# Transposes ahead of the first high pass, the f32 copy on ScalarE, and a new order of the tail's queues

### What does this kernel compute?

```python
mod = (_silu(c) @ wmod).reshape(4, 6, 1, -1)          # sa, ca, ga, sb, cb, gb
h = _layernorm(x) * (1 + ca) + sa
# attention part, a minGRU (HID 128, EXP 512)
x_in, x_skip = silu(h @ W1 + b1), silu(h @ W2 + b2)
z, h_tilde = sigmoid(x_in @ Wz + bz), x_in @ Wh + bh
hs[t] = (1 - z[t]) * hs[t-1] + z[t] * h_tilde[t]       # associative scan over the tokens
x = x + ga * ((x_skip + hs) @ Wo + bo)
# ffn part, experts by block of tokens
h = _layernorm(x) * (1 + cb) + sb
x_attn = _layernorm(h, g, b) @ attn_w + attn_b + h
y = gelu(x_attn @ w1[e] + b1[e]) @ w2[e] + b2[e]
x = x + gb * gelu(y @ next_w + next_b)
```

### What does the change do?

At the front both transposes stand ahead of the first high pass, and ScalarE makes the f32 copy xm of both pairs right after each xm_hi. The low pass does its four low-weight matmuls first and then the four with xm_lo. The small product for next_bias moves from the tail to the hidden products of the first half, in a free stretch of bank 3. In the tail the last part's down products get bank 7 instead of bank 0, and the queues of TensorE, VectorE, ScalarE and GpSimd are ordered anew, with the statistics and the modulation of the last two tiles earlier.

```diff
--- before.py
+++ after.py
@@ -110,7 +110,7 @@
         up_bank = ([bank[j][:, 0:SLOT] for j in range(J)],
                    [bank[4 + j // 2][:, (j % 2) * P:(j % 2 + 1) * P] for j in range(J)],
                    [bank[i][:, 0:P] for i in (7, 2, 3, 6)])
-        down_bank = (bank[0], bank[4], bank[0])
+        down_bank = (bank[0], bank[4], bank[7])
         folded_bank = (bank[5], bank[7])
         next_bank = (bank[1], bank[5], bank[1])
 
@@ -364,10 +364,10 @@
             mixed_low(1, 3)
             rsqrt(3, 0, PARTS[0])
             rsqrt(2, 1, PARTS[1])
+            rsqrt(2, 2, PARTS[2])
             biased(1)
-            rsqrt(2, 2, PARTS[2])
+            biased(2)
             rsqrt(3, 1, PARTS[1])
-            biased(2)
             rsqrt(3, 2, PARTS[2])
         @block.scalar
         def _(act):
@@ -388,6 +388,11 @@
                 act.wait_ge(s_n1T_psum, k + 1)
                 nc.scalar.activation(xm_hi[:, turn_cols(k)], turned1_bank[k], ACT.Identity, scale=scale1[:],
                                      bias=shift1[:]).then_inc(s_xm_hi, 1)
+
+            def turned1_full(k):
+                act.wait_ge(s_n1T_psum, k + 1)
+                nc.scalar.activation(xm[:, turn_cols(k)], turned1_bank[k], ACT.Identity, scale=scale1[:],
+                                     bias=shift1[:]).then_inc(s_xm, 1)
 
             def front_planes():
                 for j in range(J):
@@ -474,6 +479,7 @@
             act.wait_ge(s_mod1, 2)
             for k in range(2):
                 turned1_high(k)
+                turned1_full(k)
             front_planes()
             split_hi("w2")
             hidden_weight_high()
@@ -508,17 +514,15 @@
             attended_high(0)
             turned2(1)
             folded_weight(1)
+            turned2(2)
             last_residual1()
             expanded(0, range(2))
-            turned2(2)
-            expanded(0, (2,))
             attended_high(1)
-            expanded(0, (3,))
-            expanded(1, (0,))
+            expanded(0, range(2, J))
             attended_high(2)
-            expanded(1, range(1, 4))
+            expanded(1)
+            expanded(2)
             next_gelu(0)
-            expanded(2)
             next_gelu(1)
             next_gelu(2)
             act.wait_ge(s_out, len(PARTS))
@@ -581,6 +585,7 @@
 
             def turned1_low(k):
                 at = turn_cols(k)
+                dve.wait_ge(s_xm_hi, k + 1)
                 dve.wait_ge(s_xm, k + 1)
                 nc.vector.tensor_tensor(xm_lo[:, at], xm[:, at], xm_hi[:, at], ALU.subtract).then_inc(s_xm_lo, 1)
 
@@ -693,7 +698,7 @@
             def next_bias_column():
 
                 dve.wait_ge(s_next_bias_psum, 1)
-                nc.vector.tensor_scalar(next_bias[:], bank[3][:, 0:POSTS], cols[:, C_NB:C_NB + 1], None, ALU.add
+                nc.vector.tensor_scalar(next_bias[:], bank[3][:, D:D + POSTS], cols[:, C_NB:C_NB + 1], None, ALU.add
                                         ).then_inc(s_next_bias, 1)
 
             def mixed_low(p, j):
@@ -746,10 +751,8 @@
             normalised1(0)
             normalised1(1)
             dve.wait_ge(s_mod1, 2)
-            turned1_full(0)
             turned1_low(0)
             split_lo("w1")
-            turned1_full(1)
             turned1_low(1)
             split_lo("wz", blocks=range(1))
             front_low(0)
@@ -781,6 +784,7 @@
             dve.wait_ge(s_bias, 2)
             driven(0, 0)
             scanned(0, 0)
+            next_bias_column()
             dve.wait_ge(s_wa_mean, 1)
             nc.vector.tensor_tensor(raw["wa"][:, 0], raw["wa"][:, 0], bank[3][:, 0:D], ALU.subtract).then_inc(s_wa_ready, 1)
             for j in range(1, J):
@@ -835,31 +839,30 @@
             driven(3, 3)
             for j in range(2, 4):
                 scanned(3, j)
-            residual1(1)
             for j in range(2, 4):
                 summed(2, j)
+            residual1(1)
             stats2(1)
             moments2(1)
             variance2(1)
+            stats2(2)
             centred2(1)
-            next_bias_column()
+            moments2(2)
+            variance2(2)
+            modulated2(1)
             attended(0)
-            stats2(2)
-            modulated2(1)
-            moments2(2)
+            centred2(2)
+            modulated2(2)
             stats3(1)
-            variance2(2)
-            centred2(2)
+            stats3(2)
             moments3(1)
+            moments3(2)
+            variance3(1)
+            variance3(2)
             attended_low(0)
-            variance3(1)
-            modulated2(2)
-            stats3(2)
             attended(1)
-            moments3(2)
-            variance3(2)
+            attended(2)
             attended_low(1)
-            attended(2)
             attended_low(2)
             residual2(0)
             residual2(1)
@@ -900,8 +903,8 @@
                 pe.wait_ge(s_w_lo["w1"], 1)
                 for j in range(J):
                     nc.tensor.matmul(bank[j][:], w_lo["w1"][:, 0, plane(j)], xm_hi[:, at], start=False, stop=False)
-                    if j == 0:
-                        pe.wait_ge(s_xm_lo, 2)
+                pe.wait_ge(s_xm_lo, 2)
+                for j in range(J):
                     nc.tensor.matmul(bank[j][:], w_hi["w1"][:, 0, plane(j)], xm_lo[:, at], start=False, stop=True
                                      ).then_inc(s_xin_psum, 1)
 
@@ -927,6 +930,8 @@
                 pe.wait_ge(s_skip, J)
                 nc.tensor.matmul(bank[3][:, 0:D], mean_weights[:], raw["wa"][:, 0], start=True, stop=True
                                  ).then_inc(s_wa_mean, 1)
+                nc.tensor.matmul(bank[3][:, D:D + POSTS], raw["wn"][:, 0], cols[:, C_EB2:C_EB2 + POSTS], start=True, stop=True
+                                 ).then_inc(s_next_bias_psum, 1)
 
             def gate_front(i):
                 pe.wait_ge(s_w_lo["wz"], i + 1)
@@ -950,6 +955,7 @@
                     if j == 2:
                         mean_of_attention()
                     if j == 3:
+                        pe.wait_ge(s_next_bias, 1)
                         pe.wait_ge(s_wa_ready, 2)
                     for i in range(J):
                         if j == 0:
@@ -1079,8 +1085,6 @@
                         pe.wait_ge(s_folded, expert(p) + 1)
                         if p == 1:
                             pe.wait_ge(s_up[p], 2)
-                        elif p == LAST:
-                            pe.wait_ge(s_g, 1)
                     pe.wait_ge(s_up[p], j + 1)
                     mm = nc.tensor.matmul(down_bank[p][:, 0:width(p)], folded[expert(p)][:, j], up[:, j, part_cols(p)],
                                           start=j == 0, stop=j == J - 1)
@@ -1098,13 +1102,6 @@
                     at = SLOT + (i - PARTS[p].start) * P
                     nc.tensor.transpose(next_bank[p][:, at:at + P], x1[:, i], ident[:])
 
-            def next_bias_product():
-
-                pe.wait_ge(s_w_lo["wo"], 1)
-                pe.wait_ge(s_b, J)
-                nc.tensor.matmul(bank[3][:, 0:POSTS], raw["wn"][:, 0], cols[:, C_EB2:C_EB2 + POSTS], start=True, stop=True
-                                 ).then_inc(s_next_bias_psum, 1)
-
             def modulation():
 
                 pe.wait_ge(s_wmod1_in, 16)
@@ -1133,9 +1130,10 @@
             pe.wait_ge(s_ident, 1)
             transpose_n1(0)
             keep_busy(bank[0], 1)
+            transpose_n1(1)
+            keep_busy(bank[0], 1)
             front_planes_high(0)
-            transpose_n1(1)
-            keep_busy(bank[6], 2)
+            keep_busy(bank[6], 1)
             front_planes_high(1)
             front_planes_low()
             gate_front(0)
@@ -1168,7 +1166,6 @@
             for j in range(J):
                 output_block(1, j)
             turn_h2(0)
-            next_bias_product()
             residual_start()
             for e in range(POSTS):
                 pe.wait_ge(s_raw[f"dn{e}"][0], 16)
@@ -1184,31 +1181,31 @@
             fold(0, range(2, J))
             pe.wait_ge(s_b, J * LAST + 2 * J)
             fold(1, range(2))
+            fold(1, range(2, J))
             attention_turn(0)
-            fold(1, range(2, 3))
             turn_h2(1)
-            fold(1, range(3, J))
             expand_high(0, 0)
             expand_low(0, 0)
             attention(1)
+            turn_h2(2)
             expand_high(0, 1)
             expand_low(0, 1)
-            turn_h2(2)
+            attention(2)
             attention_turn(1)
-            attention(2)
             contract(0, range(1))
             expand_high(1, 0)
             expand_low(1, 0)
             expand_high(1, 1)
             expand_low(1, 1)
+            attention_turn(2)
             contract(0, range(1, 2))
-            attention_turn(2)
-            turn_x1(0)
-            contract(0, range(2, J))
             expand_high(2, 0)
             expand_low(2, 0)
             expand_high(2, 1)
             expand_low(2, 1)
```

(3 more changed lines are left out.)

### Where does the old version spend its time?

One profiled execution on the slowest core, in us unless ns is written; L12 is line 12 of the kernel. 1 busy time (PEld: TensorE's weight loads), 2 busy tenths in 40 slices (PEclk: granted clock), 3 DMA queues, 4 the chain that ended last, 5 costly groups with the idle time before them and its releaser, 6 DMA issues.

```text
span 80.9 us, 2040 instructions; the slowest of 8 cores (79.2 to 80.9 us)
## 1 busy us (share of the span) xinstructions
PE 73.7 (91%) x602; PEld 51.3 (63%) x602; DVE 56.3 (70%) x159; ACT 46.4 (57%) x104; POOL 23.2 (29%) x41
## 2 busy tenths in 40 slices
PE   0999459999999999999999999999999999989950
PEld 0363324446464444454468898999999999669940
DVE  2077773979969987019999908998899998752330
ACT  3312226996330899999954740378357812884940
POOL 5015363950300000992000000335426602740000
PEclk9999999999999999999999999999999999999999
DMA  0747899987541000000000000000000000000022
GB/s 0 227 122 161 225 366 326 253 262 173 202 188 44 0 0 4 0 0 0 0 8 0 0 0 0 0 4 8 0 0 12 0 0 0 0 12 0 4 69 61
DMA packets 3035, 5.52 MB, mean 68 GB/s; under 512 B 336, under 2 KB 976, under 8 KB 3024
## 3 DMA queue, kind: packets, MB, share of 16 engines
q1 hardware_dynamic: 2880, 5.33, 22.7%
q10 hardware_dynamic: 144, 0.07, 0.3%
HBM read 5.13 MB, written 0.26 MB: 67 GB/s over the span
## 4 chain that ended last, share of the span: by engine, by line
PE 82%; DMA 8%; DVE 2%; issue 2%; ACT 1%; SPq 1%; POOL 1%; DVEq 0%; ACTq 0%; POOLq 0%
PE bank L872 15%; PE bank L873 15%; PE bank L876 15%; PE bank L938 9%; DMA w_raw<-w 8%; PE bank L1085 5%; PE bank L942 4%; PE bank L1071 2%; PE bank L1004 2%; PE bank L1032 2%; PE bank L1001 1%; PE bank L1057 1%; PE bank L905 1%; PE bank L1065 1%; PE bank L1058 1%
## 5 line engine op out<-in xcount | busy, mean ns | idle before, releaser
L876 PE MATMUL bank<-xin_lo,wh_hi 128*128 128x128 f16 (+2 forms) x64 | 15.9, 272 | 0.0
L872 PE MATMUL bank<-xin_hi,wh_hi 128*128 128x128 f16 (+2 forms) x64 | 15.9, 272 | 0.0
L873 PE MATMUL bank<-xin_hi,wh_lo 128*128 128x128 f16 (+2 forms) x64 | 15.9, 272 | 0.0
L599 DVE SCALAR_TENSOR_TENSOR bb<-bank,bh,z 128x128 f32<-128x128 f32 (+2 forms) x16 | 7.4, 465 | 6.2 <-ACT z L422 4.2
L307 POOL TENSOR_TENSOR rstd<-var_eps,minus_half 128x2 f32<-128x2 f32 (+1 forms) x10 | 6.6, 661 | 12.9 <-DVE var_eps L553 12.9
L422 ACT ACTIVATE z<-bank,lead_sb 128x128 f32<-128x128 f32 (+2 forms) x16 | 7.5, 472 | 4.3 <-PE bank L876 4.2
L872 PE MATMUL bank<-xin_hi,wz_hi 128*128 128x128 f16 (+1 forms) x48 | 9.8, 237 | 0.0
L876 PE MATMUL bank<-xin_lo,wz_hi 128*128 128x128 f16 (+1 forms) x48 | 9.8, 237 | 0.0
L873 PE MATMUL bank<-xin_hi,wz_lo 128*128 128x128 f16 (+1 forms) x48 | 9.8, 237 | 0.0
L319 POOL TENSOR_TENSOR s_lo<-wh_raw,s_hi 128x256 f16<-128x256 f32 (+1 forms) x7 | 4.4, 622 | 18.2 <-ACT s_hi L435 18.2
L313 POOL TENSOR_TENSOR xin_lo<-hs,xin_hi 128x512 f16<-128x512 f32 x4 | 4.5, 1158 | 11.6 <-ACT xin_hi L412 11.6
(11 more groups left out here) (140 smaller groups left out, 178.2 us busy)
## 6 DMA issues: line engine op xcount, KB each, us to landing
wz_raw<-wz SPq DMA_DIRECT2D x4, 256.0 KB, 7.3
wh_raw<-wh SPq DMA_DIRECT2D x2, 512.0 KB, 10.0
w_raw<-w SPq DMA_DIRECT2D x2, 256.0 KB, 6.6
up_raw<-up SPq DMA_DIRECT2D x2, 256.0 KB, 13.1
dn_raw<-dn SPq DMA_DIRECT2D x2, 256.0 KB, 12.9
mid_sb<-mid SPq DMA_DIRECT2D x1, 384.0 KB, 8.7
lead_sb<-lead SPq DMA_DIRECT2D x1, 271.5 KB, 3.3
lead_sb<-own SPq DMA_DIRECT2D x1, 256.0 KB, 7.0
```

Source lines behind the costliest of these rows:

```text
L599: nc.vector.scalar_tensor_tensor(out=bb[:, j, at], in0=hidden_bank(grp, j), scalar=bh64[:, j:j + 1], in1=z[:, j, at], op0=ALU.add, op1=ALU ...
L872: nc.tensor.matmul(psum, w_hi[n][:, block, w_cols], v_hi, start=first, stop=False)
L873: nc.tensor.matmul(psum, w_lo[n][:, block, w_cols], v_hi, start=False, stop=False)
L876: return nc.tensor.matmul(psum, w_hi[n][:, block, w_cols], v_lo, start=False, stop=final)
```

### How fast was the old version?

| | before |
|---|---|
| time, median of 3 runs | 82.73 us (82.62 to 82.81) |
| the profiled execution's own time | 82.41 us |
| its span, slowest core (core 1) | 80.9 us (cores 79.2 to 80.9) |
| granted TensorE clock, mean | 1.000 on core 1, 0.977 to 1.000 over the cores |
| TensorE matmul (PE) busy | 73.7 us, 91% |
| VectorE (DVE) busy | 56.3 us, 70% |
| ScalarE (ACT) busy | 46.4 us, 57% |
| GpSimd (POOL) busy | 23.2 us, 29% |
| chain of waits, by engine | PE 82%, DMA 8%, DVE 2%, issue 2%, ACT 1% |

### What was expected?

The prediction took the front to be bound by one chain from normalised tokens to gate products, and the tail by short waits with TensorE nearly full. Sum: 82.73 - 1.35 + 1.0 = 82.4 us, range 81.5 to 83.1.

### Faster or slower?

Change in run time: +2.8%.

The changed kernel takes 85.26 us (median of 4 runs, 84.73 to 86.12); the kernel before, on the same chip, takes 82.68 us (82.47 to 82.81). The ratio is 1.0285, with a 95% interval from 1.0216 to 1.0354: slower. The ratios here compare fast executions alone and leave out slow ones: those more than 1.5% longer than the fastest of the same kernel, or with one die behind the other.

A forecast was written before the change was run, and what follows sets the result against it.

The forecast's parts named there:

- 82.4 us, faster: Whole kernel: 82.4 us predicted against 82.73 before, with a chance of 0.56 for faster by over 0.2%.
- gain of 1.35 us at the front: Front: early transposes and f32 copies on ScalarE start the gate products near 12.4 instead of 13.82; 1.35 us saved.
- loss of 1.0 us in the tail: Tail: VectorE's new order delays the first low up products by 1.3 us, of which 1.0 reaches the end.
- The prediction's own way to the other side: Tail: later xa_lo makes later parts' up products wait behind ScalarE's Gelu queue; 1.7 us lost, 83.1 us; slower 0.24.
- TensorE runs without gaps from there to the tail, so the gain is carried through.: Middle, gate products to tail: TensorE has no gaps, so the front's 1.35 us should be carried through.
- the bias product costs the same in either place: Small next_bias product, moved out of the tail: its TensorE cost was to be the same in either place.
- xa moves by 1.0 us, xa_lo and the first low up products by 1.3 us.: Tail, VectorE: xa 67.73 to about 68.7, xa_lo 69.50 to 70.8, low up products 70.03 to 71.3.
- two further statistics sets: Tail, VectorE: two more statistics sets ahead of attended_low(0) were to move xa_lo from 69.50 to about 70.8.
- In return the last tile's later waits shrink; of 1.3 us I expect 1.0 to reach the end.: Tail end: shorter later waits of the last tile were to leave 1.0 of the 1.3 us delay.

### Why was the prediction wrong?

**The main cause.** The changed kernel takes 85.26 us instead of 82.68. The loss is in the tail, which takes 23.8 us instead of 21.6 on every core at full clock (counted from the start of the first output product to that of the last down product). The larger part of it comes from VectorE's new queue order, which serves the last tile ahead of the two parts that TensorE waits for. With VectorE's old tail order alone put back into the changed kernel the tail took 22.5 us, and cores at full clock spanned 80.5 us, instead of 81.8 in the changed kernel and 80.0 before. With VectorE's new order kept and the other queues put back, the tail took 24.1 us and the kernel 85.66 us. In this section xa is the f32 result of the ffn's attention part, which TensorE transposes for the up products, xa_lo its low float16 half, which the low up products need, and rstd the reciprocal standard deviation that xa is scaled by.

**"82.4 us, faster".** Wrong in sign. The forecast was a gain of 1.35 us at the front and a loss of 1.0 us in the tail. On a core at full clock the front gave 0.6 us, the tail lost 2.2 us, and the product moved into the middle cost 0.14 us; that makes the 1.8 us between the typical spans, 80.0 and 81.8 us. The rest of the 2.6 us is the slowest core: cores whose mean clock was below 0.985 span 80.7 us in the kernel before and 83.4 us in the changed one, and they are 29 of 264 before and 10 of 32 in the changed one. The prediction's own way to the other side, a tail loss of 1.7 us and 83.1 us, had the direction, but neither the size nor the wait that it named, ScalarE's Gelu queue. On core 3 of the changed kernel ScalarE took up the middle part's transposed xa 0.1 us after TensorE's transpose of it; the lost time lies ahead of that, in VectorE and in TensorE's own queue.

**The gain of 1.35 us at the front.** This term was read from core 1, the slowest of that execution. There it came nearly true: the gate products started at 12.61 us instead of 13.82. But core 1 had been late by itself: its load of w1 came late (GpSimd began to split w1 at 8.23 us, on the other seven cores at 6.76 to 7.69). On the other cores of the kernel before they started at 11.98 to 13.50, on those of the changed kernel at 12.18 to 12.86. With the front's edits alone, cores at full clock spanned 79.4 us instead of 80.0, and the kernel's time did not differ (ratio 0.9978, 0.9936 to 1.0021). What limits the start now is in part the split of the first wz piece, which waits for its load: on core 1 GpSimd began it at 10.54 us, and TensorE waited 0.62 us for VectorE's half of it. In part it is the clock. In executions of the front's edits alone the cores whose clock fell spanned 81.1 us, in the kernel before 80.7. In the traces with the new front five cores lost their clock at the front, and their gate products started at 13.93 to 14.32 us; in the kernel before the one such core started them at 13.50. Why the new front loses more there was not tested.

**"TensorE runs without gaps from there to the tail, so the gain is carried through."** Held. From the first gate product to the first output product it takes 42.15 us before and 42.14 us with the front alone on most cores (up to 42.44 on single ones); with the small bias product moved into this stretch it takes 42.28 us. That the bias product costs the same in either place was only nearly right: of these 0.14 us, 0.05 come back in the tail, where the first attention product starts 10.23 us after the first output product instead of 10.28.

**"xa moves by 1.0 us, xa_lo and the first low up products by 1.3 us."** The mechanism is what happened; the second size was too small. Counted from the first output product, xa of the first part came 1.05 us later (67.71 against 66.66 us on core 1), xa_lo 1.8 us later and the low up products 1.83 us later. I counted VectorE's steps at 0.3 us each, and left out that some of them wait for others: in the new order VectorE stood idle 0.29 us for its own moments just ahead of the two variances before xa_lo. I also listed the wrong steps ahead of xa_lo, "two further statistics sets". The middle part's statistics and moments stood there before. New are its variance, the last tile's whole set, and the last tile's modulation (0.35 us), which I did not count.

**"In return the last tile's later waits shrink; of 1.3 us I expect 1.0 to reach the end."** This step failed. The last tile's second modulated normalisation is indeed ready 0.7 us earlier, but nothing takes it: TensorE transposes it behind the low up products of the first part, which are themselves late (16.4 us after the first output product instead of 15.3). The attention product of the last tile starts at 17.2 instead of 16.05 us, and its xa at 17.8 instead of 16.75. The middle part's xa comes 1.5 us later (16.70 instead of 15.18), since it waits for an attention product that stands in TensorE's queue behind those low up products (core 3 of the changed kernel, at full clock):

```profile
70.36 0.38 PE L1071 MATMUL bank<-xa_lo,up_hi 128*128 128x256 f16 x2 [0.70 <-DVE xa_lo L691]
70.59 0.46 PE L1038 MATMUL bank<-mid_sb,h2T 128*128 128x128 f32 x2
...
71.16 0.35 DVE L684 SCALAR_TENSOR_TENSOR xa<-bank,rstd,h_biased 128x128 f32<-128x128 f32 x1 [0.94 <-PE bank L1038]
```

So of a loss of 1.83 us at the first part 2.18 us reached the end, not 1.0 of 1.3. Two pieces add up to it: the last part's first up products start 1.1 us later (20.24 instead of 19.14), and from there to the last down product it takes 3.6 us instead of 2.5, because TensorE's new order leaves two down products of the first part and the transposes of its x1 behind them. In the kernel before these stood ahead and took 1.1 us (74.01 to 75.10 us on core 1). The prediction had no term for this second piece. With VectorE's old order put back it stayed, at 3.6 us; with VectorE's new order kept and the other three queues put back it was gone, at 2.5 us.

**Which step of VectorE's order it is.** Not one of them alone. With the first part's xa and xa_lo moved ahead again, the low up products came back by 0.9 us, but the tail only by 0.3 us, as the middle part's xa then waited for its rstd. With the middle part's statistics ahead as well the tail came back by 0.6 us, and xa_lo was late again. Only the whole old order gave 1.3 us. Over the measured orders the tail ended 6.5 to 7.1 us after the middle part's xa began (21.64 against 15.18, 22.51 against 15.69, 23.82 against 16.70, 24.14 against 17.08), so that xa is the one to watch. It is not the whole chain: with the front's edits alone that xa began 0.3 us earlier than before (14.87) and the tail still took 21.64 us. That xa_lo ahead of the last tile's modulation would give the rest was argued from the trace and not tried.

**The clock.** I had not thought of it. In the profiled execution two cores were granted half the clock for about three us after TensorE's idle stretches in the tail, and their tails took 25.0 and 25.1 us instead of 23.8: 1.2 us more, and one of them was the slowest core. It could not be taken away by itself: with zeros multiplied in those idle stretches no core of the profiled execution lost its clock in the tail, and the kernel still took 84.88 us, since another core lost its clock at the front. Fallen clocks did become rarer, 4 of 32 cores instead of 10 of 32, which points to the idle stretches as what adds them. How often it falls in which place was not settled; only one execution of each kernel has a trace.

### What carries over to other kernels?

Read a gain from the cores that are typical, not from the slowest one alone: its own bad luck (a late load, a fallen clock) looks like a structural wait, and the next execution's slowest core has another. Then ask what the change does to a core that has such bad luck, for that core sets the time: here the front gave 0.6 us on typical cores and cost 0.4 us on those whose clock fell.

When a last piece of work is moved ahead in a strict queue, list who waits for each step that it passes. Here TensorE waited for two of them, and the piece that came early lay waiting in TensorE's queue.

If a tail is a chain through four engines, correct one late step and look for the next limit before you count the gain: 0.9 us at the first wait was worth 0.3 us at the end.

### What did the runs show of the hardware?

The same work with the same waits can lower the granted clock on one core and not on another. On core 1 of the changed kernel it fell to 0.50 after four stretches of 1 us with TensorE busy 0.74, 0.71, 0.51 and 0.30; the longest single wait in them was 0.70 us. Core 3 ran the same program, with its tail 0.43 us earlier. In stretches cut 0.43 us earlier it had 0.74, 0.70, 0.51 and 0.30, and it kept 1.00:

```profile
66.57:67.57 1.00, 0.74 (x7) 0.55 (x5) 0.86 (x6) 0.54 (x1) 0.69 (x2) 1.00 0.00 0
67.57:68.57 1.00, 0.70 (x3) 0.41 (x3) 0.90 (x5) 0.14 (x1) 0.63 (x2) 1.00 0.00 0
68.57:69.57 1.00, 0.51 (x4) 0.32 (x4) 0.70 (x5) 0.90 (x3) 0.45 (x1) 1.00 0.00 0
69.57:70.57 1.00, 0.30 (x3) 0.14 (x3) 0.64 (x3) 0.00 (x0) 0.70 (x2) 1.00 0.02 8
70.57:71.57 1.00, 1.00 (x11) 0.91 (x9) 0.35 (x1) 0.31 (x2) 0.36 (x1) 1.00 0.00 0
```

Two engines can hold each other up at the front. In one execution (core 6, changed kernel with VectorE's old tail order) two normalisations on VectorE took 1.34 us while GpSimd split two weights. The first ended at 8.26 us and the second at 8.88, each 0.07 to 0.08 us after the end of a split. On cores 0, 5 and 7 of this execution, where no split ran beside them, the two took 0.60 us. On core 6 TensorE waited for them 0.61 and 0.32 us, its clock fell to 0.50 by 10 us, and the gate products started at 14.32 us instead of about 12.3:

```profile
7.54 1.34 DVE L578 TENSOR_SCALAR n<-lead_sb,mean_var,rstd 128x128 f32<-128x128 f32 x2 [0.40 <-POOL rstd L307]
7.56 0.62 POOL L300 TENSOR_SCALAR w_hi<-w_raw 128x512 f16<-128x512 f32 x1
...
8.19 0.62 POOL L300 TENSOR_SCALAR wz_hi<-wz_raw 128x512 f16<-128x512 f32 x1
8.40 0.30 PE L889 MATMUL bank<-ident,n 128*128 128x128 f32 x1 [0.61 <-DVE n L578]
...
9.03 0.40 PE L889 MATMUL bank<-ident,n 128*128 128x128 f32 x1 [0.32 <-DVE n L578]
```

That this made the clock fall is not shown. On cores 1, 2 and 4 of the same execution the two took 1.15 to 1.16 us beside two splits as well, and their clocks stayed at 1.00. In the kernel before the clock of core 7 fell at the front though its two took 0.60 us.

The Trainium skill, "SBUF — State Buffer", "SBUF: two separate sides", says that VectorE and GpSimd share a pair of ports, and that of a GpSimd instruction and a VectorE instruction that uses the pair (in a two-port mode, or with two inputs from SBUF) the one that starts first blocks the other for the whole instruction. By that rule the trace agrees in the lengths, if these normalisations use the pair, which no run here shows; the first of them stands in the record 0.02 us ahead of the split that it ended after.
